# A transformer block on Trainium2: the latents' columns of the transposed P copied by the scalar engine instead of the vector engine

### Which function is being tuned?

```python
xn, ln = _ln(x, g_x, b_x), _ln(latents, g_l, b_l)        # 16 x 512 x 512, 16 x 64 x 512
q = ln @ w_q
k, v = split(concatenate([xn, ln], axis=1) @ w_kv)       # 512 + 64 keys, 8 heads of 64
sim = einsum('bhid,bhjd->bhij', q * scale, k)            # P has 576 columns
attn = softmax(where(mask, sim, -max))
out = einsum('bhij,bhjd->bhid', attn, v)
return _ln(out @ w_out, g_o, b_o)
```

### Which lines change?

The vector engine's function `tail_of_p` and its calls are taken out. The scalar engine's `copy_p` does the same copy right behind its own.

```diff
@@ vector engine
-            def tail_of_p(b, n):
-                j, idx = n % 2, C * b + n
-                bank = taken(("pt", b, n))
-                if idx >= 2:
-                    on.wait_ge(v_weighed, idx - 1)
-                e.tensor_copy(p_t[j][0:LQ, CS, :], psum[0:LQ, bank, 0:P]).then_inc(drained[bank])
-
...
-                    if old and slot < 2:
-                        tail_of_p(b - 1, slot + 2)
-                    if cur and slot >= 6:
-                        tail_of_p(b, slot - 6)
@@ scalar engine, copy_p(b, n)
                 copy(p_t[j][:, 0:CS, :].rearrange("p c n -> p (c n)"), psum[:, bank, :], drained[bank])
+                bank = taken(("pt", b, n))
+                copy(p_t[j][0:LQ, CS, :], psum[0:LQ, bank, 0:P], drained[bank])
```

### Where does the old version spend its time?

The page is one execution under the profiler, slowest core; times in us unless marked ns, Lnnn a source line. Parts: engine busy times, 40 slices in busy tenths (PEclk is TensorE's granted clock), DMA queues, the critical chain, the costliest instruction groups (busy, mean ns, idle before and its releaser), DMA issues.

```text
span 1081.8 us, 16910 instructions
## 1 busy us (share of the span) xinstructions
PE 999.9 (92%) x6468; PEld 781.8 (72%) x6468; DVE 791.9 (73%) x1824; ACT 446.8 (41%) x875; POOL 146.6 (14%) x163
## 2 busy tenths in 40 slices
PE   4999999999999999999999999989999779999995
PEld 4887887788777787887887887445556467777784
DVE  6355787987988988979879853455556588888873
ACT  3534455446545553654555443244433322222220
POOL 1310011210212112112102110212212000000000
PEclk9999999999999999999999999999999889999998
DMA  6855341442344233423414350520004050000000
GB/s 235 261 154 165 76 122 62 125 125 89 85 115 132 84 97 108 132 62 108 130 55 115 98 166 1 186 97 1 1 1 157 0 214 10 11 10 11 10 11 19
DMA packets 72448, 98.52 MB, mean 91 GB/s; under 512 B 38320, under 2 KB 47152, under 8 KB 70064
## 3 DMA queue, kind: packets, MB, share of 16 engines
q1 hardware_dynamic: 65008, 72.80, 22.9%
q0 software_dynamic: 7360, 24.65, 7.2%
HBM read 67.54 MB, written 29.88 MB: 90 GB/s over the span
## 4 chain that ended last, share of the span: by engine, by line
PE 61%; DVE 26%; ACT 6%; issue 5%; DMA 1%; POOL 0%; SPq 0%; DVEq 0%; ACTq 0%
PE ps_banks L145 13%; PE ps_banks L147 13%; PE ps_banks L146 13%; PE ps_banks L526 10%; PE ps_banks L405 7%; PE ps_banks L500 2%; DVE sb_b_stats L733 1%; DVE sb_eh_xn L886 1%; DVE sb_eh_amax L874 1%; DVE sb_wq_big L906 1%; DVE sb_w_q L914 1%; DVE sb_ctx L746 1%; DVE sb_kT_lo L772 1%; DVE sb_hid_q L914 1%; DVE sb_eh_big L906 1%
## 5 line engine op out<-in xcount | busy, mean ns | idle before, releaser
L145 PE MATMUL ps_banks<-sb_zT_hi,sb_wkv_hi 128*128 128x512 f32 x256 | 106.2, 415 | 3.8 <-DVE sb_kT_lo L772 3.8
L145 PE MATMUL ps_banks<-sb_wkv_hi,sb_zT_hi 128*128 128x512 f32 x256 | 104.9, 410 | 0.0
L147 PE MATMUL ps_banks<-sb_wkv_hi,sb_zT_lo 128*128 128x512 f32 x256 | 100.4, 392 | 0.0
L147 PE MATMUL ps_banks<-sb_zT_hi,sb_wkv_lo 128*128 128x512 f32 x256 | 100.4, 392 | 0.0
L146 PE MATMUL ps_banks<-sb_zT_lo,sb_wkv_hi 128*128 128x512 f32 x256 | 99.9, 390 | 0.0
L146 PE MATMUL ps_banks<-sb_wkv_lo,sb_zT_hi 128*128 128x512 f32 x256 | 99.8, 390 | 0.0
L1247 ACT ACTIVATE sb_kT_hi<-ps_banks 128x512 fp32r<-128x512 f32 x64 | 38.2, 596 | 148.1 <-PE ps_banks L147 148.1
L145 PE MATMUL ps_banks<-sb_wgu,sb_z_hi 128*128 128x512 f32 (+1 forms) x192 | 74.7, 389 | 2.4 <-DVE sb_z_lo L772 2.4
L146 PE MATMUL ps_banks<-sb_wgu,sb_z_hi 128*128 128x512 f32 (+1 forms) x192 | 73.0, 380 | 0.0
L147 PE MATMUL ps_banks<-sb_wgu,sb_z_lo 128*128 128x512 f32 (+1 forms) x192 | 72.9, 380 | 0.0
L772 DVE TENSOR_TENSOR sb_zT_lo<-sb_zfull,sb_zT_hi 128x512 fp32r<-128x512 f32 x64 | 44.2, 690 | 28.5 <-ACT sb_zT_hi L1291 28.3
(11 more groups left out here) (229 smaller groups left out, 2469.9 us busy)
## 6 DMA issues: line engine op xcount, KB each, us to landing
sb_ctx<-in_ctx SPq DMA_DIRECT2D x16, 1024.0 KB, 5.9
sb_wgu<-scratch_wgu SPq DMA_DIRECT2D x8, 1024.0 KB, 9.8
scratch_wgu<-sb_w_hi POOLq DMA_DIRECT2D x22, 256.0 KB, 3.0
scratch_wgu<-sb_w_lo POOLq DMA_DIRECT2D x22, 256.0 KB, 3.3
sb_wdn<-scratch_wdn SPq DMA_DIRECT2D x2, 2816.0 KB, 13.1
scratch_q<-sb_a_qk POOLq DMA_DIRECT2D x8, 512.0 KB, 6.2
sb_qpack<-scratch_q SPq DMA_DIRECT2D x32, 128.0 KB, 5.9
sb_wgu<-scratch_wgu SPq DMA_DIRECT2D x4, 768.0 KB, 12.2
```

Of the source, the lines that this page charges most:

```text
L145: e.matmul(o, wh, xh, start=i == 0, stop=False)
L147: m = e.matmul(o, wl, xh, start=False, stop=i == n - 1)
```

### How long did it take before?

| | |
|---|---|
| median of 3 runs | 1084.87 us (1082.9 to 1085.31) |
| the profiled execution | 1083.58 us, span 1081.8 us |
| TensorE (PE) busy | 999.9 us, 92% |
| VectorE (DVE) busy | 791.9 us, 73% |
| ScalarE (ACT) busy | 446.8 us, 41% |
| 250 to 400 us: PE, DVE, ACT busy | 142.80, 128.30, 76.73 of 150 us |
| granted TensorE clock, mean | 0.987 of full |
| chain that ended last | PE 61%, DVE 26%, ACT 6%, issue 5%, DMA 1% |

### What happened to the run time?

Change in run time: -0.17%.

| | before | with the change |
|---|---|---|
| median of 19 runs each | 1084.33 us (1081.65 to 1085.45) | 1081.94 us (1080.33 to 1084.02) |
| ratio of the times | | 0.9983, 95% interval 0.9975 to 0.9990 |
| the profiled execution | 1083.58 us, span 1081.8 us | 1083.21 us, span 1081.4 us |

The change is 0.17% faster: 0.0017 x 1084.33 = 1.8 us, between 1.1 and 2.7 us. A second series, of 10 runs against 19 of before, gave 1082.09 us against 1084.73, a ratio of 0.9979 (0.9966 to 0.9993). The forecast was 1081.2 us.

A forecast was written before the change was run, and what follows sets the result against it. TensorE was taken to bound the kernel from about 100 to 690 us. Gains of 3.2 us from batch pairs and 0.5 us from DVE's transpose waits made 3.7 us, giving 1081.2 us, likely between 1078 and 1085.5.

The forecast's parts named there:

- main term: In the batches, DVE's shorter dense stretch cuts TensorE's waits by 0.4 us for each of about 8 batch pairs, 3.2 us.
- its few waits for DVE: From about 100 to 690 us, TensorE waits late for DVE at `sb_kT_lo`, 3.8 us, and `sb_w_q`, 3.5 us.
- DVE's dense stretch: Every second batch, DVE runs almost gapless from latents' copy to `sb_w_q`; losing slots 0 and 1's copies shortens this 0.40 us.
- 0.5 us for the places where DVE stood waiting for the transpose: Where DVE stood waiting for the transpose ahead of the moved copy, removing that copy gains 0.5 us.
- ACT has room for the copies: Behind its context-column copy ACT idled 0.60 us, so the new copy mostly fits; `sb_v` waits, about 0.8 us each, stay.
- The way to the other side: ACT falls behind in slots 6 and 7; 16 `sb_v` waits grow 4.8 us in all, leaving 1 us loss against 3.7 gain.
- The likeliest case: Whole kernel faster by over 0.2%, chance 0.60.
- the case that had 0.30: Whole kernel's time within 0.2% of before, chance 0.30.

### Why was the prediction right in direction and range, and too large in its main term?

The main cause of the measured 1.8 us: a few of the 64 copies stood on the vector engine ahead of something that TensorE waited for, `sb_kT_lo` (the low half of the split K) in six odd batches and the normalised `sb_y` after the last. A batch has eight slots, and the copies stand in slots 0, 1, 6 and 7. The fifteen copies in slot 0 of the batches give 1.3 us over the batches (moved alone: 534.10 to 532.77 us between the same two instructions of TensorE, time ratio 0.9990, 0.9979 to 1.0000). The two after the last batch give 0.99 us, since the vector engine stood 2.59 us at the first of them with the normalisation behind it ready. With these 17 moved together the same marks show both gains, 1.35 and 0.99 us; the time of that kernel does not show them (ratio 0.9998, 0.9986 to 1.0011). The other 47, moved alone, give 0.23 us.

- **TensorE bounds the kernel, and its few waits for DVE are where the gain lies.** Right. Only the waits for `sb_kT_lo` (3.8 to 2.6 us) and for `sb_y` (0.8 to none) shrank.
- **Two copies leave DVE's dense stretch, it shrinks by 0.40 us, and the wait of 0.69 us for `sb_w_q` falls to about 0.3.** This step failed. The two copies did leave the stretch, but the wait for `sb_w_q` stayed (3.5 to 3.4 us in all). Between the second copy and `sb_w_q` stands `sb_b_ve`, a DVE instruction on four columns that cannot end before GpSimd's add on `sb_y_row`: it grew from 0.95 to 1.14 us and took the second 0.20 us back. With that add done by DVE, the same move was worth 0.40 us per pair of batches, 2.37 us in place of 1.34. Even then the one wait for `sb_w_q` did not fall by 0.40: the wait for `sb_kT_lo` comes first (at 271 us, `sb_w_q` at 282, in one batch), not behind it as the prediction had it, and took the first copy's 0.20 us (0.70 to 0.50), so that 0.2 was left for `sb_w_q` (0.74 to 0.55). The timeline of before had shown the hold by GpSimd: `sb_b_ve` with 0.95 us where its like takes 0.17.
- **0.4 us for about 8 pairs of batches, 3.2 us.** Mis-sized on both factors: 6 steps of about 0.22 us, 1.34 us. The waits of TensorE had shown the count: 6 for `sb_kT_lo` and 5 for `sb_w_q`.
- **0.5 us for the places where DVE stood waiting for the transpose.** Right in kind, too small: 0.99 us, all in one place. The 30.9 us that DVE had idled ahead of this copy were otherwise not worth anything, since the instructions behind it soon waited for TensorE themselves (the idle time before the masked maximum rose from 6.9 to 29.4 us).
- **ACT has room for the copies, and TensorE's wait for `sb_v`, which ends with ACT, stays.** Right: 12.4 us in 16 times before and after. A copy lengthens ACT's work by 0.15 us (0.75 us for the pair of copies, 0.60 for the one).
- **The way to the other side,** ACT falling behind in slots 6 and 7, did not come about in any run.
- **The sum and the chances.** 3.7 us were forecast and 1.8 measured (1.1 to 2.7); by the trace it is 2.3, the main term 1.9 us too large and the small one 0.5 too small. The likeliest case was put at faster by over 0.2%, with 0.60; it came out at 0.17%, in the case that had 0.30, though the interval (0.10 to 0.25%) reaches over the bound.

The traces count 2.3 us of gain and the first series of runs 1.8, the second 2.3; these agree within the intervals. Single runs are blurred on both sides of the batches. Ahead of them, the first mark stands between 98.07 and 101.76 us in the eight traces of this study, and no run shows why. Further on it is TensorE's clock: in three of eight traces it stood at 1.2 GHz for 3.4 us at about 705 us and cost 1.7 us. All three are of kernels in which the wait for `sb_y` was gone (three of four such traces, none of the four others), so it is open whether the change brings a part of this cost itself. In the kernel with 17 copies moved the mean granted clock was 0.9853 over 10 runs and 0.9870 over the 19 of before; the difference of 0.0017 x 1083.6 = 1.8 us of full clock would hide its gain. That is an estimate, and where in those runs the clock was lower is not known; why that kernel had the lower clock more often was not settled.

### What carries over to other kernels?

Moving work off a busy but not bounding engine is worth what stood behind it in a wait of the bounding engine, not its busy time: find the few instances ahead of such a wait and size only those. Before counting a lead through to the next wait, look in between for an instruction that lasts far longer than its like; it may be tied to another engine, as here, and then swallows the lead. And where instruction order is the same, compare distances between marks in the traces: they resolved 0.1 us here, where whole times resolved 1 us.

### What did the runs show of the hardware?

**A DVE instruction of four columns held by a GpSimd add.** `sb_b_ve` (a tensor_scalar on 128x4) takes 0.17 us alone. It takes 0.82 to 0.95 us when it comes 0.53 to 0.67 us into a 1.45 us add of GpSimd on two SBUF operands (or 0.41 to 0.44 us into one of 1.30 us), and 1.01 to 1.14 us when it comes about 0.2 us earlier in the same add; it ends 0.03 to 0.05 us behind the add each time. With the add gone from GpSimd it is 0.17 us in every batch. The bn_aggr instructions of DVE ran through the same add without growing (0.83 us for four with it and without). The Trainium skill, page "SBUF — State Buffer", section "Who interferes with whom", says that a tensor_scalar in a two-port mode and a GpSimd instruction take a shared pair of ports as a whole, so that the later one is blocked to the end of the earlier; by that rule the length must track the add's end, and the traces agree; no run here shows which mode this instruction ran in.

**The same small copy costs both engines about the same.** Behind another copy from PSUM, the 64x128 copy added 0.15 us on ACT, against 0.20 us from start to start on DVE; the durations shown, 0.26 and 0.28 us, overlap their neighbours.

**The clock behind a wait of 2 to 2.5 us.** TensorE waits for `sb_a_row` in every kernel here, 2.5 us or 1.9. In three traces the granted clock then fell to 1.2 GHz for 3.4 us, in five it did not, and two traces of the same kernel differed in it. All three with the drop lack the wait of 0.8 us for `sb_y` about 35 us earlier, as does one without it; the four others have that wait. So a difference of 1.7 us between two single traces can be this alone.
